# A layer-normed band attention plus ffn kernel laid out per batch row, unrolled, with its own SBUF place for every tile

**Profiler page.** How to read it: one execution, slowest core, us unless ns; L and a number is a source line. 1 busy time by engine, 2 the same in 40 slices (tenths; PEclk the granted TensorE clock), 3 DMA queues, 4 the chain that set the end, 5 groups by cost and what they waited for, 6 DMA issues and landing times.

```text
span 56.2 us, 1766 instructions
## 1 busy us (share of the span) xinstructions
PE 51.9 (92%) x564; PEld 44.8 (80%) x564; DVE 39.9 (71%) x164; ACT 34.0 (60%) x121; POOL 32.8 (58%) x69
## 2 busy tenths in 40 slices
PE   2999999999999999999999999999999999999700
PEld 2998888663889969996897899689888968999600
DVE  2345979939994499699678978967485570986830
ACT  0280397694295859849945994894599556448100
POOL 5724483380064875897897489789808817441800
PEclk9999999999999999999999999999999999999999
DMA  0499375666000000005003200410240320410633
GB/s 0 137 309 290 62 211 179 184 187 182 18 0 0 0 0 0 0 12 165 27 6 103 84 0 0 142 45 0 67 120 12 108 79 0 137 49 0 187 89 98
DMA packets 9104, 4.62 MB, mean 82 GB/s; under 512 B 501, under 2 KB 9098, under 8 KB 9098
## 3 DMA queue, kind: packets, MB, share of 16 engines
q1 hardware_dynamic: 8676, 4.21, 26.2%
q10 hardware_dynamic: 422, 0.33, 1.9%
HBM read 2.44 MB, written 2.10 MB: 81 GB/s over the span
## 4 chain that ended last, share of the span: by engine, by line
PE 90%; DVE 2%; ACT 1%; issue 1%; DVEq 0%; POOL 0%; ACTq 0%; POOLq 0%
PE sx_ps L692 13%; PE y_ps L715 13%; PE z_ps L659 11%; PE s_ps L673 8%; PE o_ps L723 7%; PE o_ps L705 7%; PE xT_ps L652 5%; PE w_ps L705 5%; DVE res_out L521 1%; PE xT_ps L731 1%; PE xT_ps L747 1%; PE z_ps L757 1%; PE w_ps L731 1%; ACT sq_junk L446 1%; PE y_ps L752 1%; PE w_ps L820 1%
## 5 line engine op out<-in xcount | busy, mean ns | idle before, releaser
L492 DVE TENSOR_TENSOR sm<-s_ps,mask 128x320 f32<-128x320 f32 x16 | 7.2, 485 | 4.8 <-PE s_ps L673 4.8
L715 PEld LDWEIGHTS y_ps<-wf_sb,xtT 128*128 128x128 f32 x56 | 7.7, 191 | 3.2 <-issue 2.9
L296 POOL TENSOR_TENSOR res_out<-att,xy 128x512 f32<-128x512 f32 x6 | 7.6, 1272 | 2.8 <-DVE att L506 2.7
L715 PE MATMUL y_ps<-wf_sb,xtT 128*128 128x128 f32 x56 | 9.0, 286 | 0.0
L692 PE MATMUL sx_ps<-sm,xt 128*128 128x160 f32 (+1 forms) x56 | 8.5, 295 | 0.0
L271 POOL TENSOR_TENSOR rstd<-vareps,minus_half 128x4 f32<-128x4 f32 x8 | 8.1, 1010 | 0.6
L692 PEld LDWEIGHTS sx_ps<-sm,xt 128*128 128x128 f32 x56 | 7.8, 190 | 0.1
L659 PE MATMUL z_ps<-xtT,g_sb 128*128 128x512 f32 x14 | 7.5, 618 | 0.0
L288 POOL TENSOR_TENSOR rstd<-vareps,minus_half 128x4 f32<-128x4 f32 x7 | 7.1, 1016 | 0.6
L369 ACT ACTIVATE xt<-x_sb,shift,rstd 128x128 f32<-128x128 f32 (+1 forms) x16 | 7.4, 483 | 0.0
L463 DVE BATCH_NORM_STATS2 stats<-x_sb 128x6 f32 (+1 forms) x28 | 6.5, 280 | 0.6 <-DMA x_sb<-in_L_attn_x_dram 0.6
(11 more groups left out here) (146 smaller groups left out, 103.9 us busy)
## 6 DMA issues: line engine op xcount, KB each, us to landing
x_sb<-in_L_attn_x_dram SPq DMA_DIRECT2D x7, 256.0 KB, 2.8
out_dram<-res_out SPq DMA_DIRECT2D x7, 256.0 KB, 2.3
out_dram<-res_out SPq DMA_DIRECT2D x2, 128.0 KB, 1.8
wqkv_sb<-in_L_attn_W_qkv_dram ACTq DMA_DIRECT2D x1, 192.0 KB, 3.6
x_sb<-in_L_attn_x_dram SPq DMA_DIRECT2D x1, 128.0 KB, 2.4
x_sb<-in_L_attn_x_dram ACTq DMA_DIRECT2D x1, 128.0 KB, 2.7
wf_raw<-in_L_ffn_kernel_dram SPq DMA_DIRECT2D x1, 64.0 KB, 3.8
lnw_b<-in_L_attn_ln_w_dram SPq DMA_DIRECT2D x1, 64.0 KB, 3.2
```

The lines of the kernel that those rows point to most:

```text
L296: nc.gpsimd.tensor_tensor(res_out[h][:, :, :], att[h][:, :, :], xy[h][:, :, :], ALU.add).then_inc(res_ready[h], 1)
L492: nc.vector.tensor_tensor(sm[h][:, 2 * n:2 * n + 2, :], s_ps[n][:, 0:2 * REACH].rearrange("p (k r) -> p k r", k=2), mask[:, :].unsqueeze(1 ...
L715: last = nc.tensor.matmul(y_ps[:, k * C:(k + 1) * C], xtT[h][:, k * C:(k + 1) * C], wf_sb[:, :], start=True, stop=True)
```

**Old kernel.**

| what | before |
|---|---|
| time, median of 3 runs | 56.56 us (56.52 to 56.87) |
| span of the profiled execution | 56.2 us |
| TensorE busy | 51.9 us (92%) |
| VectorE, ScalarE, GpSimd busy | 39.9, 34.0, 32.8 us |
| HBM read and written | 2.44 and 2.10 MB |
| share of TensorE in the chain that ended last | 90% |
| granted TensorE clock | 9 tenths or more in every slice |

**Computes.**

```python
def reference(x, W_qkv, b_qkv, ln_w, ln_b, kernel, bias, a, b):   # x: (4, 1024, 128) float32
    xn = layernorm(x)                              # over the 128 channels
    q, k, v = split(xn @ W_qkv + b_qkv, 3)
    scores = (q @ k.T) / sqrt(128 * 32) * band     # band: query i sees keys i-31 .. i, no softmax
    att = layernorm(scores @ v) * ln_w + ln_b
    w = int4_quantise(kernel)                      # scale = max|kernel| / 7, round, clip, times scale
    ffn = xn @ w + bias + (xn @ a) @ b
    return x + att + ffn
```

**Patch.** Every tile gets its own place in SBUF (`xt`, `xtT`, `zT`, `sm`, `sxT`, `att`, `res_out` for all 32), and the loop is written out. The scores of a batch row, eight tiles, are one stage over three banks (three tiles in each of the first two, two in the third), masked by three instructions. Transposes and projections of all units share one bank, `tz_ps`, where they had one each. The statistics are grouped as 2, 2, 4, 8, 8 and 8 tiles. The ffn of a unit stands later in TensorE's order, the residual of a unit is added in place into `x_sb`, and that of the last unit is added by VectorE and no longer by TensorE. The loads of x are all on the SyncE queue, without waits between them; the query and key weights are one load and the value weights another. In the diff, lines with "-" are shown only for what has no successor.

```diff
+        BY_ACT = frozenset(t for t in range(NT) if t % TILES < 2) - {0, 5} | {3}
+        BY_POOL = frozenset((10, 11, 14, 15))
+        BY_DVE = frozenset(range(NT)) - BY_ACT - BY_POOL
+        GROUPS_OF = ((0, 2), (2, 4), (4, 8), (8, 16), (16, 24), (24, 32))
...
+            for n in range(2):
+                half = slice(n * HALF, (n + 1) * HALF)
+                sp.dma_start(x_sb[:, half, :], x_v[0, :, half, :]).then_inc(x_first_in[n], 16)
+            sp.dma_start(x_sb[:, TILES:2 * TILES, :], x_v[1]).then_inc(x_in[1], 16)
             sp.dma_start(wf_raw[:, :], w_ffn).then_inc(wf_in, 16)
+            for u in range(2, 4):
+                sp.dma_start(x_sb[:, u * TILES:(u + 1) * TILES, :], x_v[u]).then_inc(x_in[u], 16)
...
+            for g in range(4):
+                inverse_deviation(g)
+            for t in sorted(BY_POOL):
+                normalise(t)
+            second_norm(0)
+            inverse_deviation(4)
+            second_norm(1)
+            inverse_deviation(5)
+            finish(0)
+            second_norm(2)
+            finish(1)
+            second_norm(3)
+            finish(2)
+            second_norm(4)
+            finish(3)
+            second_norm(5)
+            finish(4)
+            second_norm(6)
+            finish(5)
             for n in range(2):
+                half = slice((UNITS - 1) * TILES + n * HALF, (UNITS - 1) * TILES + (n + 1) * HALF)
+                pool.wait_ge(vareps2_ready, n + 1)
+                nc.gpsimd.tensor_tensor(rstd2[:, half], vareps2[:, half], minus_half[:, 0:HALF],
                                         ALU.pow).then_inc(rstd2_ready, 1)
+            finish(6)
...
             act.dma_start(bqkv_rows[:, :], b_qkv.rearrange("(n c) -> n c", c=C)).then_inc(bqkv_in, 16)
+            act.dma_start(wqkv_sb[:, 0:2 * C], w_qkv[:, 0:2 * C]).then_inc(wqk_in, 16)
+            act.dma_start(wqkv_sb[:, 2 * C:3 * C], w_qkv[:, 2 * C:3 * C]).then_inc(wv_in, 16)
...
+            def evacuate_xT(u):
+                act.wait_ge(xT_done, pieces(u))
+                nc.scalar.activation(xtT[:, u * UTOK:(u + 1) * UTOK], tz_ps[:, :], ACT.Copy).then_inc(xtT_ready, 1)
...
+            normalise(8)
+            normalise(9)
+            evacuate_sx(0, sx_ps)
+            normalise(12)
+            normalise(13)
+            evacuate_xT(2)
+            square_sums(0)
+            evacuate_sx(1, sx_ps)
+            evacuate_z(2)
+            evacuate_xT(3)
+            square_sums(1)
+            evacuate_z(3)
...
+            normalise(16)
+            normalise(17)
             act.wait_ge(wf_done, 1)
+            nc.scalar.activation(wf_sb[:, :], y_ps[:, 0:C], ACT.Copy).then_inc(wf_ready, 1)
+            normalise(20)
+            normalise(21)
+            row(1)
+            row(2)
+            evacuate_sx(6, sx_ps)
+            evacuate_sx(7, tz_ps)
+            square_sums(6)
+            square_sums(7, range(0, HALF))
+            square_sums(7, range(HALF, TILES))
...
+            def mask_scores(b, n, bank, first, end):
+                dve.wait_ge(s_done, masked(b, n))
+                lead = (8 * b + PER_BANK * bank) * REACH
+                flat = sm[:, :, :].rearrange("p t r -> p (t r)")
+                nc.vector.tensor_tensor(flat[:, lead + first:lead + end], s_ps[bank][:, first:end],
+                                        mask[:, :, :].rearrange("p t r -> p (t r)")[:, first:end],
+                                        ALU.mult).then_inc(sm_ready, 1)
...
+            aggregate(1)
+            dve.wait_ge(bias_ready, 1)
+            dve.wait_ge(qkvT_done, 2)
+            nc.vector.tensor_scalar(qkvT[:, C:2 * C], o_ps[1][:, 0:C], float(C), bias_col[:, 1:2],
+                                    ALU.mult, ALU.add).then_inc(kT_ready, 1)
...
             dve.wait_ge(gmax_done, 1)
+            link(2, nc.vector.tensor_reduce(gmax, o_ps[1][:, 0:C], AX.X, ALU.max))
+            moments(12)
+            dve.wait_ge(dve_chain, 2)
+            link(3, nc.vector.tensor_scalar(q0, gmax, 1.0 / QMAX, None, ALU.mult))
+            moments(13)
+            dve.wait_ge(dve_chain, 3)
+            link(4, nc.vector.scalar_tensor_tensor(e7a, q0, -(QMAX + 1.0), gmax, ALU.mult, ALU.add))
+            moments(14)
+            dve.wait_ge(dve_chain, 4)
+            link(5, nc.vector.tensor_tensor(e7, e7a, q0, ALU.add))
+            moments(15)
+            dve.wait_ge(dve_chain, 5)
+            link(6, nc.vector.scalar_tensor_tensor(scale, e7, 1.0 / QMAX, q0, ALU.mult, ALU.add))
+            aggregate(3)
+            dve.wait_ge(mask_set, 1)
+            mask_scores(0, 1, 0, 0, 3 * REACH)
+            mask_scores(0, 2, 1, 0, C)
...
+            second_norm(0)
+            for t in (18, 19, 22, 23):
+                normalise(t)
+            mask_row(1)
+            second_norm(1)
+            for t in range(24, 32):
+                moments(t)
+            aggregate(5)
+            add_residual(0)
+            second_norm(2)
+            add_residual(1)
+            for t in (26, 27, 30, 31):
+                normalise(t)
+            add_residual(2)
+            mask_row(2)
+            second_norm(3)
+            add_residual(3)
+            second_norm(4)
+            add_residual(4)
+            mask_row(3)
+            second_norm(5)
+            add_residual(5)
+            second_norm(6)
             for n in range(2):
+                first = (UNITS - 1) * TILES + n * HALF
+                half = slice(first, first + HALF)
+                dve.wait_ge(ssq_ready, UNITS + n)
+                nc.vector.tensor_scalar(vareps2[:, half], ssq[:, half], EPS, None, ALU.add).then_inc(vareps2_ready, 1)
+            last_tiles = slice((UNITS - 1) * TILES, NT)
+            nc.vector.tensor_tensor(att[:, last_tiles, :], o_ps[1][:, :].rearrange("p (k c) -> p k c", k=TILES),
+                                    lnw_b[:, :].unsqueeze(1).to_broadcast([C, TILES, C]),
+                                    ALU.mult).then_inc(weighted, 1)
+            add_residual(6)
+            dve.wait_ge(y_done, UNITS)
+            nc.vector.tensor_tensor(x_sb[:, last_tiles, :], s_ps[0][:, :].rearrange("p (k c) -> p k c", k=TILES),
+                                    x_sb[:, last_tiles, :], ALU.add).then_inc(xy_ready, 1)
             dve.wait_ge(weighted, 1)
+            dve.wait_ge(xy_ready, UNITS)
             for n in range(2):
+                dve.wait_ge(rstd2_ready, UNITS + n)
+                for k in range(HALF):
+                    t = (UNITS - 1) * TILES + n * HALF + k
+                    last = nc.vector.scalar_tensor_tensor(res_out[:, t, :], att[:, t, :], rstd2[:, t:t + 1],
+                                                          x_sb[:, t, :], ALU.mult, ALU.add)
+                last.then_inc(last_ready, 1)
...
+            def transpose_unit(u):
+                pe.wait_ge(zT_ready, pieces(u - 1) if u > 1 else 1)
+                transpose_tiles(tz_ps, u * TILES, TILES)
+            def project_z(u):
+                pe.wait_ge(xtT_ready, pieces(u))
+                nc.tensor.matmul(tz_ps[:, :], g_sb[:, :], xtT[:, u * UTOK:(u + 1) * UTOK],
+                                 start=True, stop=True).then_inc(z_done, 1)
...
+            def scores(b):
+                pe.wait_ge(zT_ready, pieces(2 * b + 1))
+                pe.wait_ge(sm_ready, masked(b, 0))
+                scores_of(b, range(0, 3))
+                scores_of(b, range(3, 6))
+                scores_of(b, range(6, 8))
...
+            keep_busy(WARM, y_ps)
+            pe.wait_ge(ident_set, 1)
+            pe.wait_ge(bqkv_in, 16)
+            nc.tensor.matmul(sx_ps[:, 0:3], bqkv_rows[:, :], ident[0:3, 0:3], start=True, stop=True).then_inc(bias_done, 1)
+            keep_busy(2, y_ps)
             pe.wait_ge(centre_set, 1)
+            pe.wait_ge(wqk_in, 16)
+            for n in range(2):
+                nc.tensor.matmul(o_ps[n][:, 0:C], wqkv_sb[:, n * C:(n + 1) * C], centre[:, :],
                                  start=True, stop=True).then_inc(qkvT_done, 1)
+            keep_busy(2, tz_ps)
+            pe.wait_ge(qT_ready, 1)
+            pe.wait_ge(kT_ready, 1)
+            nc.tensor.matmul(o_ps[0][:, 0:C], qkvT[:, 0:C], qkvT[:, C:2 * C], start=True, stop=True).then_inc(g_done, 1)
+            keep_busy(1, tz_ps)
+            transpose_tiles(tz_ps, 0, HALF)
+            pe.wait_ge(wv_in, 16)
+            nc.tensor.matmul(y_ps[:, 0:C], wqkv_sb[:, 2 * C:3 * C], centre[:, :],
+                             start=True, stop=True).then_inc(qkvT_done, 1)
+            pe.wait_ge(bias_ready, 1)
+            transpose_tiles(sx_ps, HALF, HALF)
+            pe.wait_ge(g_ready, 1)
+            pe.wait_ge(xtT_ready, 1)
+            nc.tensor.matmul(tz_ps[:, 0:HTOK], g_sb[:, :], xtT[:, 0:HTOK], start=True, stop=True).then_inc(z_done, 1)
             pe.wait_ge(dmax_ready, 1)
+            nc.tensor.matmul(o_ps[1][:, 0:C], ones[:, :], dmax[:, :], start=True, stop=True).then_inc(gmax_done, 1)
+            pe.wait_ge(xtT_ready, 2)
...
```

(220 more changed lines are left out.)

715 lines of the change are left out of this document (247 added, 468 removed).

**Forecast.** The prediction took TensorE to bound the kernel before. It summed 56.6 + 1.7 (start) + 1.5 (second stage) + 2.5 (tail) - 0.9 (identity matmuls) = 61.4 us, lowered to 60.5 for overlapping waits, range 57.3 to 63.8.

**After the run.** Run time went up by 15.2%.

The changed kernel takes 65.29 us (65.14 to 65.37), the kernel before 56.54 us on the same chip: a ratio of 1.152 (95% interval 1.148 to 1.157), 8.75 us slower. In both kernels the time is 1.7 us above the span (56.59 against 54.9, 65.32 against 63.6).

A forecast was written before the change was run, and what follows sets the result against it.

The forecast's parts named there:

- the tail's term: Tail: GpSimd's powers and additions run one behind the other, less what TensorE's two last ffn units cover; 2.5 us lost.
- TensorE's work stays and the four identity matmuls, 0.9 us, go: TensorE: the eight units' matrix work is kept; four matmuls adding the residual at the end go, saving 0.9 us.
- The start loses 1.5 to 2 us: Start: third unit's transposes wait for GpSimd's power over eight columns and come at 18 to 19 us; 1.7 us in the sum.
- The prediction's way to the other side: Smaller first weight load, unrolling and deferred ffn free TensorE of waits from about 6 us; near 54.8 us; faster by over 1%: 0.13.
- The bank that transposes and projections share, with ScalarE's queue, costs 1.5 us: Second stage: two of the third to fifth units' steps stand behind an eviction, 0.7 to 0.9 us each, about 1.5 us.
- Nothing else holds the middle: Middle: unstated; the sum had terms only for start, second stage, tail and removed matmuls, so no other wait was counted.
- Some of the waits will overlap: Whole sum: some of the added waits hide one another, so 61.4 us was taken down to 60.5 us.

The follow-up runs named there:

- three reorderings: Changed kernel with the tail's order, unit 1's residual ahead of unit 2's second norm, and unit 3's transposes in the ffn's bank: 61.15 us, ratio 1.083.

**Why the prediction was right in direction and wrong in size.**

The main cause of the 8.75 us: the new order makes engines that work strictly in order wait at the head of their queues while ready work stands behind, and it leaves two units' closing work for the end. Against the kernel before with only its loops written out (span 55.0 us, against 63.6), TensorE ends 4.2 us later although 0.9 us of its work is gone, because its waits grew from 0.7 to 5.6 us, and from its end to the end of the span it is 7.45 us in place of 3.1. Moving a few instructions in the queues, with no work changed but the bank of one unit's transposes, took the kernel from 65.29 to 61.15 us; moving one eviction back to ScalarE took another copy from 65.29 to 63.97 us. So edits show the queues' order for 4.1 and 1.3 us; most of the longer tail is read from the traces and was not taken away by any edit. Unrolling is not the cause: alone it cost 0.6%.

The forecast was 60.5 us with a range up to 63.8; it was 65.29. The step that failed most is the tail's term, 2.5 us for what measured 4.4; next are a wait of 1.6 us in the middle that the sum had at nothing, and 0.9 us taken off for waits that were to overlap. Together they are 4.4 of the 4.8 us missed. Step by step:

- **TensorE's work stays and the four identity matmuls, 0.9 us, go.** Right: its waits grew by 4.9 us, its end moved by 4.2, and the difference is these 0.9 us within 0.2.
- **The start loses 1.5 to 2 us.** The size was nearly right: the third unit's transposes came at 17.22 us against 16.40, and behind them still stood the attention product of the first unit (0.89) and three weight products (about 0.22 each), which makes 2.4 us by position; the waits up to there grew by 1.8. The power over eight columns took 1.64 us (1.7 estimated). About half of the 2.4 us was not named, though: VectorE stood at the head of its queue for the key weights' product, with the second unit's statistics behind it. How long it stood differs between executions with this order (1.9, 1.2 and 0.5 us in three), but in each the second unit's transposes started 5.90 us behind that product; with the eviction on ScalarE it was 4.80, and the time fell by 1.3 us, to 63.97. The prediction's way to the other side, a start freed of waits by the smaller load and the written-out loops, did not come about: the loops written out alone left the span at 55.0 us.
- **The bank that transposes and projections share, with ScalarE's queue, costs 1.5 us.** Right in sum (waits of 0.7, 0.6 and 0.2 us), but only the 0.7 is the bank: the other two are for evictions whose result TensorE needs in any bank. With the transposes of the fourth unit in another bank they came 0.85 us earlier, and the kernel took 64.72 us, 0.6 less.
- **Nothing else holds the middle.** This step failed silently, because the sum had no term for it: TensorE waited 1.6 us for the residual of the second unit, which stood on VectorE behind a norm that had waited 4.3 us for its power, and GpSimd had put that power behind an addition and behind a power whose statistics came late (begun at 30.67 us). With the residual ahead of the norm the kernel took 63.16 us, 2.1 less.
- **The tail costs 2.5 us more.** The mechanism, units' closing work queued up behind TensorE's end, was right, and the term mis-sized: it is 4.4 us. The sum counted GpSimd's queue and let TensorE's last ffn cover much of it. It left out VectorE, which idled 3.6 us for the power of the seventh unit and then worked almost without a gap from 56.05 to 60.90 us (4.76 of 4.85 us busy): the seventh unit's weighting, the last unit's variances (ready to be taken from about 55.7 us, taken at 57.09), a weighting, two residuals and four closing operations. The last result stood 4.75 us behind TensorE's end, where the kernel before, written out, has 0.78; that is 4.0 of the 4.4 us, and the stores behind it are the other 0.4 (2.7 us against 2.3). Reordering the two queues gave back 0.95 us; the other 3.4 us are by the traces mainly VectorE's work on two units; no run shortened that work.
- **"Some of the waits will overlap", 61.4 taken down to 60.5.** Wrong way: the waits sit one behind the other on the path. Counted from the second unit's transposes to the end of the span, which takes the executions' different starts out, the tail's order alone gave 1.0 us, the residual ahead of the norm 1.9 us and all three reorderings 3.75 us; the difference is the bank's 0.85 us.

The queues of VectorE and GpSimd let nothing ready pass what waits: the residual could be added when the ffn of the second unit ended (33.85 us in the changed kernel, 32.71 + 1.14) and ran at 36.43 us, directly behind the norm. The Trainium skill, "PSUM — Partial Sum Buffer", section "Engine vs sequencer instructions", says the same: ScalarE, VectorE and GpSimd queues are strictly first in, first out. Not all of VectorE's 12.2 us of waits for powers cost time, though: with the three reorderings 4.6 us of them were left, 7.6 less, and the kernel was 4.1 us faster.

What was not run: the eviction on ScalarE together with the three reorderings; if it adds too, that is about 60 us. Whether the tail's 3.4 us go when VectorE has less to do there was not tried either.

**What to carry to other kernels.**

When an order is rewritten, walk each in-order engine's queue and ask of each instruction that waits what stands ready behind it; here one eviction at the head of VectorE's queue cost the whole kernel 1.3 us. The price is what stands behind, and not the length of the wait. Size a tail by every engine that works in it, up to the last store, and not by the engine that looks longest. Waits that end one behind the other on the bounding engine added up here, so a sum of them is not to be shaded down without naming which wait hides which.

**What the runs showed of the hardware.**

VectorE's normalising of four tiles took 1.13 us in the changed kernel at 23.80 us and 2.09 us at 37.03, where GpSimd's addition ran beside it: one of the four instructions took 1324 ns and ended about when the addition did, the others 333 to 338 ns. With the three reorderings the same four ended at 34.24 us, ahead of the addition (34.33), and took 1.11 us:

```profile
23.80 1.13 DVE L465 TENSOR_SCALAR xt<-x_sb,rstd,shift 128x128 f32<-128x128 f32 x4 [1.32 <-POOL shift L266]
...
37.03 2.09 DVE L465 TENSOR_SCALAR xt<-x_sb,rstd,shift 128x128 f32<-128x128 f32 x4
37.25 1.27 POOL L287 TENSOR_TENSOR res_out<-att,x_sb 128x512 f32<-128x512 f32 x1 [1.90 <-DVE x_sb L485]
```

The closing operations of the tail show the same: at 59.22 us, beside GpSimd's addition from 58.70 to 59.96, the first of the four took 889 ns and the others 339.

The Trainium skill, "SBUF — State Buffer", section "SBUF: two separate sides", tells of a port pair that VectorE, for some kinds of its instructions, and GpSimd lock for a whole instruction. These traces fit that: a single instruction is stretched, by 0.99 us and by 0.55 us, until the addition is over.

GpSimd's power grows with its columns: in the changed kernel 0.71 us for two, 1.02 for four, 1.64 for eight.
